# Routed experts on one core: two of eight weight casts per tile go from ScalarE to GpSimd, and one VectorE step moves in its order

## The chip, the cores and the metric

The kernel runs on one core of one Trainium2 chip. The metric is the device time of an execution in microseconds (us). Three runs of the kernel before took 1383.57, 1387.18 and 1389.17 us; the median is 1387.18.

## The reference

The input `x` is 8 x 512 x 256 in float32. A layernorm and an mLSTM-like attention over a context come first, then a mixture of experts. The change touches only the routed experts:

```python
xn = rmsnorm(u, g_routed)                       # u: layernormed tokens, 4096 x 256
h = gelu(einsum('btc,ech->bteh', xn, W1_r) + b1_r)   # 8 experts, 256 -> 1024
routed = einsum('bteh,ehc->btec', h, W2_r) + b2_r    # 1024 -> 256
scores = sigmoid(u @ centroids)
gpk, i_topk = top_k(scores, 2)                  # each token keeps 2 experts
h_r = (gpk / scores.sum(-1) * routed[top 2]).sum()
out = u + h_shared + h_r
```

## The kernel before

The attention, the two shared experts and the routing run first, to about 900 us. They write every token's row, once per chosen expert, into a sorted buffer in HBM (`sorted_tokens`). What follows is the routed part, the last block of the program (L1080 to L1321). It works through NT = 39 tiles of T = 256 token rows; each tile has one expert, whose number is read on the chip.

Full float32 products are made from three passes with a high part and a low part of each operand: `whi` is the weight rounded to the type that TensorE (PE) multiplies, and `wlo = raw - whi`. For tokens it is `xhi`, `xlo` (from the scaled, transposed `xT`), for the hidden values `hhi`, `hlo` (from `hraw`). One tile's weights, W1 and W2, are 4096 numbers in each of 128 partitions. They are split in M = 8 pieces of 512: pieces 0 to 3 are W1, 4 to 7 are W2.

A body is one pass of the loop over tiles. In body n each engine has M = 8 steps m:

- PE: at the start of a body it waits for `xhi`, `xlo` and the four low pieces of W1 of this tile. Up-step m is six matmuls (L1157) into one of four PSUM banks. Behind each stands a down-step of six matmuls (L1137), four steps later than its up-step, so that steps 4 to 7 of a tile's second product fall into the next body. At m = 3 PE transposes the next tile's tokens (L1121).
- ScalarE (ACT): per step one gelu into `hraw` (L1207), per two steps one rounding copy `hhi` (L1212), after m = 4 two scaled outputs `yt` of the tile before (L1193), and in every step the cast of piece m of the next tile, `whi` (L1185).
- VectorE (DVE): per two steps `hlo` (L1274), in every step the low piece `wlo` (L1232) of the next tile, at m = 3 the next tile's `xT` (L1241), at m = 5 `xlo` by `tokens_low` (L1246), at m = 7 the four small steps of `owners` (L1254 to L1260), which give the gates and target rows.
- GpSimd (POOL): `xhi` of the next tile (L1297), then the two indirect transfers that add the tile before to the output (L1306).
- SyncE (SP): the loads of tokens and weights (L1101 to L1109) for a tile two ahead, after the last `wlo` and the `owners` of the tile that used the buffers.

In body 0 the next tile's pieces come two per step, in steps 4 to 7 (`pieces_at`). Every engine runs its own instructions in the written order; semaphores alone tie them together. Where the text says `whi` 6, it means piece 6 of the next tile, and `hraw` 4 the gelu of step 4. The two waits at which the reader should look stand in PE's `body`:

```python
pe.wait_ge(t_xhi, n + 1)
pe.wait_ge(t_xlo, n + 1)
pe.wait_ge(t_wlo, M * n + NP1)
```

Of the kernel before, what the change touches and what calls it, by code (L numbers as in the profile page):

```python
# [19 lines left out]
def xattn_moe_kernel(nc, x, ctxt, ig_w, ig_b, fg_w, fg_b, ln_scale, g_s, W1_s, b1_s, W2_s, b2_s,  # L20
# [9 lines left out]
    M = HID // P  # L30
# [8 lines left out]
    NT = (B * S * TOPK + NE * (T - 1)) // T  # L39
# [20 lines left out]
    with whole:  # L60
# [3 lines left out]
        def sem(name):  # L64
            return whole.enter_context(nc.semaphore(name))
# [973 lines left out]
        PIECE = 2 * WN // M  # L1039
        NP1 = WN // PIECE  # L1040
        gr_col = Cc("gr_col", [P, KD])
        raw = [Cc(f"raw_{i}", [P, 2 * WN]) for i in range(2)]
# [18 lines left out]
        t_w1 = [sem(f"t_w1{i}") for i in range(2)]  # L1061
        t_w2 = [sem(f"t_w2{i}") for i in range(2)]
        t_b1 = [sem(f"t_b1{i}") for i in range(2)]
        t_whi, t_wlo = sem("t_whi"), sem("t_wlo")
        t_tr, t_xraw, t_xhi, t_xlo = sem("t_tr"), sem("t_xraw"), sem("t_xhi"), sem("t_xlo")
        t_up, t_gelu, t_hhi, t_hlo, t_step = (sem(n) for n in ("t_up", "t_gelu", "t_hhi", "t_hlo", "t_step"))
        t_y = sem("t_y")
# [6 lines left out]
        y_bank = [psum[NU + i * YB:NU + (i + 1) * YB] for i in range(2)]  # L1074
        x_bank = psum[6:8]


        XSTEP = 3

# [7 lines left out]
        with nc.Block() as block:  # L1087
# [84 lines left out]
            @block.scalar  # L1172
            def _(sc):
                def weights(n, i, r, m):

                    if m == 0:
                        sc.wait_ge(t_w1[i], 16 * r + 16)
                    if m == NP1:
                        sc.wait_ge(t_w2[i], 16 * r + 16)
                    if n > 1 and m == 0:  # L1180
                        sc.wait_ge(t_up, M * (n - 1))
                    if n > 1 and m == NP1:
                        sc.wait_ge(t_step, M * (n - 1))
                    psl = slice(m * PIECE, (m + 1) * PIECE)
                    nc.scalar.copy(whi[i][:, psl], raw[i][:, psl]).then_inc(t_whi, 1)  # L1185

                def output(n, i, r):
                    sc.wait_ge(t_step, M * n + M)
                    sc.wait_ge(t_meta, n + 1)
                    if n > 1:  # L1190
                        sc.wait_ge(t_acc, 16 * TJ * (n - 1))
                    for j in range(TJ):
                        last = nc.scalar.activation(yt[i][:, j, :], y_bank[i][j * D // 512][:, (j * D) % 512:(j * D) % 512 + D],  # L1193
                                                    ACT.Copy, scale=gate[n % NG][:, j:j + 1])
                    last.then_inc(t_y, 1)

                def body(n, i, r):
                    if n == 0:
                        for m in range(NP1):
                            weights(0, 0, 0, m)  # L1200
                    sc.wait_ge(t_b1[i], 16 * r + 16)
                    for m in range(M):
                        sc.wait_ge(t_up, M * n + m + 1)
                        if not (n == 0 and m < NHB):

                            sc.wait_ge(t_step, M * n + m - NHB + 1)
                        nc.scalar.activation(hraw[:, m % NHB, :], psum[m % NU][:, 0:T], ACT.Gelu,  # L1207
                                             bias=b1[i][:, m:m + 1]).then_inc(t_gelu, 1)
                        if m % 2:
                            h = m % NHB  # L1210
                            sc.wait_ge(t_gelu, M * n + m + 1)
                            nc.scalar.copy(hhi[:, h - 1:h + 1, :], hraw[:, h - 1:h + 1, :]).then_inc(t_hhi, 1)  # L1212
                        if m == LAG and n > 0:
                            output(n - 1, 1 - i, r - 1 + i)
                        if n == 0 and m < NP1:
                            weights(0, 0, 0, NP1 + m)
                        for piece in pieces_at(n, m):
                            weights(n + 1, 1 - i, r + i, piece)
                    if n == NT - 1:
                        output(n, i, r)  # L1220
                for n in range(NT):
                    body(n, n % 2, n // 2)

            @block.vector
            def _(dve):
                dve.wait_ge(s_gr, 16)

                def weights(n, i, m):

                    dve.wait_ge(t_whi, M * n + m + 1)  # L1230
                    psl = slice(m * PIECE, (m + 1) * PIECE)
                    nc.vector.tensor_tensor(wlo[i][:, psl], raw[i][:, psl], whi[i][:, psl].bitcast(fp32),  # L1232
                                            ALU.subtract).then_inc(t_wlo, 1)

                def tokens(n, i):

                    dve.wait_ge(t_tr, n + 1)
                    if n > 0:
                        dve.wait_ge(t_xlo, n)
                    for k in range(KD):  # L1240
                        last = nc.vector.tensor_scalar(xT[:, k, :], x_bank[k][:, 0:T], gr_col[:, k:k + 1], None, ALU.mult)  # L1241
                    last.then_inc(t_xraw, 1)

                def tokens_low(n, i):
                    dve.wait_ge(t_xhi, n + 1)
                    nc.vector.tensor_tensor(xlo[i][:, :, :], xT[:, :, :], xhi[i][:, :, :].bitcast(fp32),  # L1246
                                            ALU.subtract).then_inc(t_xlo, 1)

                def owners(n, i):
                    dve.wait_ge(t_tr, n + 1)  # L1250
                    if n >= NG:
                        dve.wait_ge(t_acc, 16 * TJ * (n - NG + 1))
                    x_, f = xt[i], XW - 1
                    nc.vector.tensor_tensor(gate[n % NG][:, :].unsqueeze(2), x_[:, :, 0:1], x_[:, :, f:f + 1], ALU.add)  # L1254
                    nc.vector.tensor_tensor(tokf[:, :].unsqueeze(2), x_[:, :, 1:2], x_[:, :, f - 1:f], ALU.add).then_inc(t_own, 1)
                    dve.wait_ge(t_own, 2 * n + 1)
                    nc.vector.scalar_tensor_tensor(padf[:, :], tokf[:, :], 0.0, pad_token[:, n, :],
                                                   ALU.is_equal, ALU.mult).then_inc(t_own, 1)
                    dve.wait_ge(t_own, 2 * n + 2)
                    nc.vector.scalar_tensor_tensor(token[n % NG][:, :], tokf[:, :], -1.0, padf[:, :], ALU.add, ALU.add  # L1260
                                                   ).then_inc(t_meta, 1)

                def body(n, i, r):
                    if n == 0:
                        tokens(0, 0)
                        tokens_low(0, 0)
                        for m in range(NP1):
                            weights(0, 0, m)
                        owners(0, 0)
                    for m in range(M):  # L1270
                        if m % 2:
                            h = m % NHB
                            dve.wait_ge(t_hhi, (M * n + m) // 2 + 1)
                            nc.vector.tensor_tensor(hlo[:, h - 1:h + 1, :], hraw[:, h - 1:h + 1, :],  # L1274
                                                    hhi[:, h - 1:h + 1, :].bitcast(fp32), ALU.subtract).then_inc(t_hlo, 1)
                        if n == 0 and m < NP1:
                            weights(0, 0, NP1 + m)
                        if n < NT - 1 and m == XSTEP + 2:
                            tokens_low(n + 1, 1 - i)
                        for piece in pieces_at(n, m):  # L1280
                            weights(n + 1, 1 - i, piece)
                        if n < NT - 1:
                            if m == XSTEP:
                                tokens(n + 1, 1 - i)
                            if m == M - 1:
                                owners(n + 1, 1 - i)
                for n in range(NT):
                    body(n, n % 2, n // 2)

            @block.gpsimd  # L1290
            def _(pool):
                def tokens(n, i):

                    if n > 1:
                        pool.wait_ge(t_up, M * (n - 1))
                    pool.wait_ge(t_xraw, n + 1)
                    nc.gpsimd.tensor_copy(xhi[i][:, :, :], xT[:, :, :]).then_inc(t_xhi, 1)  # L1297
# [12 lines left out]
                def body(n, i, r):  # L1310
                    if n == 0:
                        tokens(0, 0)
                    if n < NT - 1:
                        tokens(n + 1, 1 - i)
                    if n > 0:
                        add_up(n - 1, 1 - i)
                    if n == NT - 1:
                        add_up(n, i)
                for n in range(NT):
                    body(n, n % 2, n // 2)  # L1320
# [26 lines left out]
```

## Time and profile before

| | before |
|---|---|
| median of 3 runs | 1387.18 us |
| profiled execution | 1383.57 us, its span 1381.8 us |
| PE matmul busy | 1151.6 us (83%) |
| VectorE busy | 956.7 us (69%) |
| ScalarE busy | 801.9 us (58%) |
| GpSimd busy | 346.5 us (25%) |
| routed part | from about 900 us to the end |

The profile is one execution, taken by the hardware profiler. Busy time is time in which an engine had an instruction under way; the time of branches, semaphores and DMA issue is not in it. Matmuls overlap each other, and their ends are modelled, so the distance between their starts says more than their length. A share over the whole span mixes stages, so the rows below are of single stretches of the routed part. A wait is idle time of an engine, put down to the event that ended it.

### The profile page before, as it was taken

How to read it: one execution, taken by the hardware profiler on the slowest of the kernel's cores; microseconds unless marked ns; L12 is line 12 of the kernel's file. 1: busy time of each engine (PE TensorE's matmuls, PEld its weight loads, DVE VectorE, ACT ScalarE, POOL GpSimd, SP SyncE). 2: the span in 40 equal slices, each digit the busy share in tenths (PEclk: the TensorE clock that was granted, in tenths of full speed). 3: DMA queues.
4: the chain of work that ended last, by engine and by line, in shares of the span. 5: the costliest groups of instructions: out<-in, count | busy, mean ns of one | idle time of the engine just before them, and what ended most of it. 6: DMA issues, size and time to landing. Idle time of an engine off the chain costs nothing. (4 is left out here: it accounts for less than half of the span.)

```text
span 1381.8 us, 21817 instructions
## 1 busy us (share of the span) xinstructions
PE 1151.6 (83%) x7861; PEld 1004.9 (73%) x7861; DVE 956.7 (69%) x2351; ACT 801.9 (58%) x1376; POOL 346.5 (25%) x319
## 2 busy tenths in 40 slices
PE   0263698798797897897898988859999999999996
PEld 0141577577585676676676677759999999999996
DVE  2357558659569568567667564358888888888883
ACT  2111345455355544554553534359999999999995
POOL 2412122132041041041031201003333333333332
PEclk9987799999899999999998999979999999999998
DMA  4799930001000000011010001078888888888882
GB/s 130 214 271 268 290 107 31 31 32 31 31 32 31 31 32 31 31 50 35 14 43 16 24 8 35 13 233 233 227 229 227 227 227 230 229 230 229 228 229 27
DMA packets 172559, 168.05 MB, mean 122 GB/s; under 512 B 48362, under 2 KB 159860, under 8 KB 172452
## 3 DMA queue, kind: packets, MB, share of 16 engines
q1 hardware_dynamic: 120884, 109.43, 25.5%
q10 hardware_dynamic: 37264, 38.54, 10.8%
q0 software_dynamic: 14304, 18.69, 8.2%
q8 instruction: 63, 1.03, 0.3%
q14 instruction: 44, 0.36, 0.1%
HBM read 109.42 MB, written 57.22 MB: 121 GB/s over the span
## 5 line engine op out<-in xcount | busy, mean ns | idle before, releaser
L1232 DVE TENSOR_TENSOR wlo<-raw,whi 128x512 fp32r<-128x512 f32 x312 | 220.2, 718 | 19.2 <-ACT whi L1185 15.0
L1185 ACT CAST whi<-raw 128x512 fp32r<-128x512 f32 x312 | 191.2, 615 | 15.4 <-DMA raw<-in_L_ffn_W_r_dram 15.2
L523 ACT ACTIVATE shared_hraw<-bank,b1s 128x512 f32<-128x512 f32 x128 | 88.0, 688 | 182.4 <-PE bank L988 175.3
L973 PE MATMUL bank<-whs,shared_hhi 128*128 128x256 f32 x512 | 150.8, 295 | 45.5 <-DVE shared_hlo L727 45.5
L1157 PE MATMUL bank<-xhi,whi 128*128 128x256 f32 x624 | 176.5, 283 | 6.6 <-DVE wlo L1232 6.6
L1137 PE MATMUL bank<-whi,hhi 128*128 128x256 f32 x624 | 177.3, 284 | 0.0
L1157 PE MATMUL bank<-xlo,whi 128*128 128x256 f32 x624 | 175.6, 281 | 0.0
L1157 PE MATMUL bank<-xhi,wlo 128*128 128x256 f32 x624 | 175.6, 281 | 0.0
L1137 PE MATMUL bank<-whi,hlo 128*128 128x256 f32 x624 | 173.3, 278 | 0.0
L1137 PE MATMUL bank<-wlo,hhi 128*128 128x256 f32 x624 | 173.2, 278 | 0.0
L1207 ACT ACTIVATE hraw<-bank,b 128x256 f32<-128x256 f32 x312 | 148.3, 475 | 34.5 <-PE bank L1157 32.7
L727 DVE TENSOR_TENSOR shared_hlo<-shared_hraw,shared_hhi 128x512 fp32r<-128x512 f32 x128 | 89.9, 706 | 112.7 <-ACT shared_hhi L526 107.6
L458 POOL DMA_INDIRECT sorted_tokens<-rowbuf,slots x64 | 66.3, 1036 | 374.3 <-DVEq L808 357.2
L973 PE MATMUL bank<-wls,shared_hhi 128*128 128x256 f32 x512 | 147.5, 288 | 0.0
L973 PE MATMUL bank<-whs,shared_hlo 128*128 128x256 f32 x512 | 147.1, 287 | 0.0
L1274 DVE TENSOR_TENSOR hlo<-hraw,hhi 128x512 fp32r<-128x512 f32 x156 | 108.0, 692 | 53.2 <-ACT hhi L1212 47.5
L973 PEld LDWEIGHTS bank<-whs,shared_hhi 128*128 128x128 f32 x512 | 101.1, 197 | 58.5 <-DVE shared_hlo L727 54.0
L1306 POOL DMA_INDIRECT out_dram<-yt,token x78 | 134.5, 1724 | 29.2 <-issue 18.5
L988 PE MATMUL bank<-xhs,whs 128*128 128x512 f32 x256 | 117.8, 460 | 17.7 <-DVE xls L746 11.8
L1157 PEld LDWEIGHTS bank<-xhi,whi 128*128 128x128 f32 x624 | 118.9, 191 | 7.1 <-issue 7.1
L1157 PEld LDWEIGHTS bank<-xlo,whi 128*128 128x128 f32 x624 | 118.3, 190 | 0.0
L1157 PEld LDWEIGHTS bank<-xhi,wlo 128*128 128x128 f32 x624 | 118.3, 190 | 0.0
(247 smaller groups left out, 2670.7 us busy)
## 6 DMA issues: line engine op xcount, KB each, us to landing
raw<-in_L_ffn_W_r_dram SPq DMA_DIRECT2D x78, 1024.0 KB, 5.4
sorted_tokens<-base ACTq DMA_DIRECT2D x1, 33540.0 KB, 137.2
xt<-sorted_tokens SPq DMA_DIRECT2D x39, 260.0 KB, 2.9
big<-in_L_ffn_W_s_dram SPq DMA_DIRECT2D x4, 1024.0 KB
xb<-in_x_dram SPq DMA_DIRECT2D x8, 512.0 KB, 4.6
cb<-in_ctx_dram SPq DMA_DIRECT2D x8, 512.0 KB, 3.5
xr<-in_x_dram SPq DMA_DIRECT2D x8, 512.0 KB, 3.6
out_dram<-base ACTq DMA_DIRECT2D x8, 512.0 KB, 2.9
```

What stands on the lines that cost most here:

```text
L458: nc.gpsimd.indirect_dma_start(out=xs_pairs, out_offset=bass.IndirectOffsetOnAxis(ap=slots[:, k, j:j + 1], axis=0), in_=rowbuf[:, j, 2 * k ...
L523: nc.scalar.activation(hraw[:, k % NHB, :], up_bank[k % 2][:, :], ACT.Gelu, bias=b1s[:, k // M, k % M:k % M + 1]).then_inc(gelu_done, 1)
L727: tt(hlo[:, k % NHB, :], hraw[:, k % NHB, :], hhi[:, k % NHB, :].bitcast(fp32), ALU.subtract).then_inc(hlo_ready, 1)
L973: last = mm(down_bank[j // 2][:, (j % 2) * D:(j % 2 + 1) * D], h[:, k % NHB, j * P:(j + 1) * P], w[:, e, wsl], start=k == 0 and t == 0 and ...
L988: last = mm(up_bank[k % 2][:, :], w[:, e, wsl], x_[:, c, :], start=c == 0 and t == 0, stop=c == KD - 1 and t == 2)
L1137: last = nc.tensor.matmul(y_bank[i][j * D // 512][:, (j * D) % 512:(j * D) % 512 + D], l[:, h, j * P:(j + 1) * P], w[i][:, wsl], start=m = ...
L1157: last = nc.tensor.matmul(ub[:, 0:T], w[i][:, wsl], x_[i][:, k, :], start=k == 0 and t == 0, stop=k == KD - 1 and t == 2)
L1185: nc.scalar.copy(whi[i][:, psl], raw[i][:, psl]).then_inc(t_whi, 1)
L1207: nc.scalar.activation(hraw[:, m % NHB, :], psum[m % NU][:, 0:T], ACT.Gelu, bias=b1[i][:, m:m + 1]).then_inc(t_gelu, 1)
L1232: nc.vector.tensor_tensor(wlo[i][:, psl], raw[i][:, psl], whi[i][:, psl].bitcast(fp32), ALU.subtract).then_inc(t_wlo, 1)
L1274: nc.vector.tensor_tensor(hlo[:, h - 1:h + 1, :], hraw[:, h - 1:h + 1, :], hhi[:, h - 1:h + 1, :].bitcast(fp32), ALU.subtract).then_inc(t_ ...
L1306: nc.gpsimd.indirect_dma_start(out=out_r, out_offset=bass.IndirectOffsetOnAxis(ap=token[n % NG][:, j:j + 1], axis=0), in_=yt[i][:, j, :], ...
```

## The change

Pieces 3 and 7 of each tile (`BY_POOL`) are no longer cast by ScalarE but copied by GpSimd, from the same `raw` to the same `whi`, with a semaphore of their own (`t_wpool`). Of the next tile's two, GpSimd copies piece 3 ahead of `xhi`, and piece 7 behind the indirect transfers. In body 0 it also copies both of the first tile. VectorE waits for the new semaphore where it makes the low pieces 3 and 7. Besides, `tokens_low` moves on VectorE from step 5, where it stood ahead of the pieces, to step 6, behind them.

```diff
-        t_whi, t_wlo = sem("t_whi"), sem("t_wlo")
+        t_whi, t_wpool, t_wlo = sem("t_whi"), sem("t_wpool"), sem("t_wlo")
+        BY_POOL = (3, 7)
...
@@ ScalarE, weights
                     if n > 1 and m == NP1:
                         sc.wait_ge(t_step, M * (n - 1))
+                    if m in BY_POOL:
+                        return
                     psl = slice(m * PIECE, (m + 1) * PIECE)
                     nc.scalar.copy(whi[i][:, psl], raw[i][:, psl]).then_inc(t_whi, 1)
...
@@ VectorE, weights
-                    dve.wait_ge(t_whi, M * n + m + 1)
+                    if m in BY_POOL:
+                        dve.wait_ge(t_wpool, len(BY_POOL) * n + BY_POOL.index(m) + 1)
+                    else:
+                        dve.wait_ge(t_whi, (M - len(BY_POOL)) * n + m + 1 - sum(q < m for q in BY_POOL))
...
@@ VectorE, body
-                        if n < NT - 1 and m == XSTEP + 2:
-                            tokens_low(n + 1, 1 - i)
                         for piece in pieces_at(n, m):
                             weights(n + 1, 1 - i, piece)
                         if n < NT - 1:
                             if m == XSTEP:
                                 tokens(n + 1, 1 - i)
+                            if m == M - 2:
+                                tokens_low(n + 1, 1 - i)
                             if m == M - 1:
                                 owners(n + 1, 1 - i)
...
@@ GpSimd
+                def weights(n, i, r, m):
+                    pool.wait_ge(t_w1[i] if m < NP1 else t_w2[i], 16 * r + 16)
+                    if n > 1:
+                        pool.wait_ge(t_up if m < NP1 else t_step, M * (n - 1))
+                    psl = slice(m * PIECE, (m + 1) * PIECE)
+                    nc.gpsimd.tensor_copy(whi[i][:, psl], raw[i][:, psl]).then_inc(t_wpool, 1)
...
                 def body(n, i, r):
                     if n == 0:
                         tokens(0, 0)
+                        weights(0, 0, 0, BY_POOL[0])
+                        weights(0, 0, 0, BY_POOL[1])
                     if n < NT - 1:
+                        weights(n + 1, 1 - i, r + i, BY_POOL[0])
                         tokens(n + 1, 1 - i)
                     if n > 0:
                         add_up(n - 1, 1 - i)
-                    if n == NT - 1:
+                    if n < NT - 1:
+                        weights(n + 1, 1 - i, r + i, BY_POOL[1])
+                    else:
                         add_up(n, i)
```

VectorE in the kernel before, from step 4 of a body in the routed part (`wlo` of step 4, `hlo` of step 5) to its end:

```order
L1232 TENSOR_TENSOR wlo<-raw,whi 128x512
L1274 TENSOR_TENSOR hlo<-hraw,hhi 128x512
L1246 TENSOR_TENSOR xlo<-xT,xhi 128x512
L1232 TENSOR_TENSOR wlo<-raw,whi 128x512 x2
L1274 TENSOR_TENSOR hlo<-hraw,hhi 128x512
L1232 TENSOR_TENSOR wlo<-raw,whi 128x512
```

The same place in the changed kernel, where line numbers are a few higher:

```order
L1239 TENSOR_TENSOR wlo<-raw,whi 128x512
L1281 TENSOR_TENSOR hlo<-hraw,hhi 128x512
L1239 TENSOR_TENSOR wlo<-raw,whi 128x512 x2
L1253 TENSOR_TENSOR xlo<-xT,xhi 128x512
L1281 TENSOR_TENSOR hlo<-hraw,hhi 128x512
L1239 TENSOR_TENSOR wlo<-raw,whi 128x512
```

`xlo` has moved behind the low pieces 5 and 6; all else on VectorE stands as before.

GpSimd in the kernel before, from the first indirect transfers of the routed part on:

```order
L1306 DMA out_dram<-yt,token 4096x256 x2
L1297 CAST xhi<-xT 128x512
L1306 DMA out_dram<-yt,token 4096x256 x2
L1297 CAST xhi<-xT 128x512
L1306 DMA out_dram<-yt,token 4096x256 x2
```

The changed kernel from the `xhi` ahead of the first transfers:

```order
L1311 CAST xhi<-xT 128x512
L1320 DMA out_dram<-yt,token 4096x256 x2
L1304 CAST whi<-raw 128x512 x2
L1311 CAST xhi<-xT 128x512
L1320 DMA out_dram<-yt,token 4096x256 x2
L1304 CAST whi<-raw 128x512 x2
```

Between the transfers of one body and the `xhi` of the next now stand two copies: piece 7 for the next tile, and piece 3 for the one after.

## Rows read from the trace of the kernel before

**Rows 1.** The page: busy time and share of the span of each engine.

```profile
PE 1151.6 (83%) x7861; PEld 1004.9 (73%) x7861; DVE 956.7 (69%) x2351; ACT 801.9 (58%) x1376; POOL 346.5 (25%) x319
```

**Rows 2.** Stretches: length, busy us (instructions) of PE, PEld, DVE, ACT, POOL; clock, DMA.

```profile
820.00:830.00 10.00, 8.46 (x62) 7.58 (x60) 6.31 (x24) 3.69 (x6) 0.00 (x0) 1.00 0.00 0
340.00:350.00 10.00, 6.96 (x40) 6.29 (x39) 9.74 (x26) 2.90 (x4) 5.15 (x6) 0.78 0.00 0
1000.00:1050.00 50.00, 50.00 (x433) 50.00 (x432) 42.24 (x81) 45.98 (x95) 16.34 (x12) 1.00 0.87 233
```

**Rows 3.** Waits, 1000 to 1300 us: who for whom, us in total, times, longest.

```profile
DVE hlo L1274 <- ACT hhi L1212: 27.8, 53, 0.7
ACT hraw L1207 <- PE bank L1157: 18.2, 77, 0.3
```

**Rows 4.** Timeline of PE: start us, length us; a body's start, and the next one's.

```profile
1100.96 0.28 PE L1157 MATMUL bank<-xhi,whi 128*128 128x256 f32 x1
...
1112.44 0.28 PE L1137 MATMUL bank<-whi,hlo 128*128 128x256 f32 x1
1112.55 0.28 PE L1157 MATMUL bank<-xhi,whi 128*128 128x256 f32 x1
```

**Rows 5.** Timeline of DVE, 1109 to 1122 us; in brackets the idle time before.

```profile
1109.62 0.95 DVE L1232 TENSOR_TENSOR wlo<-raw,whi 128x512 fp32r<-128x512 f32 x1 [0.34 <-ACT whi L1185]
1110.65 0.69 DVE L1274 TENSOR_TENSOR hlo<-hraw,hhi 128x512 fp32r<-128x512 f32 x1
1111.26 0.68 DVE L1246 TENSOR_TENSOR xlo<-xT,xhi 128x512 fp32r<-128x512 f32 x1
1111.86 1.29 DVE L1232 TENSOR_TENSOR wlo<-raw,whi 128x512 fp32r<-128x512 f32 x2
...
1113.84 0.69 DVE L1232 TENSOR_TENSOR wlo<-raw,whi 128x512 fp32r<-128x512 f32 x1
...
1116.03 0.69 DVE L1274 TENSOR_TENSOR hlo<-hraw,hhi 128x512 fp32r<-128x512 f32 x1 [0.36 <-ACT hhi L1212]
...
1118.82 0.69 DVE L1274 TENSOR_TENSOR hlo<-hraw,hhi 128x512 fp32r<-128x512 f32 x1 [0.70 <-ACT hhi L1212]
...
1121.25 0.69 DVE L1232 TENSOR_TENSOR wlo<-raw,whi 128x512 fp32r<-128x512 f32 x1 [0.35 <-ACT whi L1185]
```

**Rows 6.** Timeline of ACT, 1107 to 1114 us, the steps 4 to 6 of a body.

```profile
1107.88 0.48 ACT L1207 ACTIVATE hraw<-bank,b 128x256 f32<-128x256 f32 x1 [0.18 <-PE bank L1157]
1108.25 0.83 ACT L1193 ACTIVATE yt<-bank,gate 128x256 f32<-128x256 f32 x2
1108.96 0.63 ACT L1185 CAST whi<-raw 128x512 fp32r<-128x512 f32 x1
...
1111.41 0.61 ACT L1185 CAST whi<-raw 128x512 fp32r<-128x512 f32 x1
...
1114.00 0.61 ACT L1185 CAST whi<-raw 128x512 fp32r<-128x512 f32 x1
```

**Rows 7.** Timeline of DVE and of PE around the start of the second body.

```profile
925.07 2.48 DVE L1232 TENSOR_TENSOR wlo<-raw,whi 128x512 fp32r<-128x512 f32 x4
...
926.60 0.36 PE L1157 MATMUL bank<-xhi,whi 128*128 128x256 f32 x1 [1.49 <-DVE wlo L1232]
926.80 0.28 PE L1157 MATMUL bank<-xlo,whi 128*128 128x256 f32 x1
```

**Rows 8.** Groups, 1000 to 1300 us: count, busy us, mean ns, idle before.

```profile
L1185 ACT CAST whi<-raw 128x512 fp32r<-128x512 f32 x208 | 127.9, 615 | 0.0
```

**Rows 9.** Timeline of POOL, 1109 to 1122 us.

```profile
1109.42 0.61 POOL L1297 CAST xhi<-xT 128x512 fp32r<-128x512 f32 x1 [7.06 <-DVE xT L1241]
...
1112.32 1.64 POOL L1306 DMA_INDIRECT out_dram<-yt,token  x1 [0.30 <-issue]
1121.33 1.09 POOL L1297 CAST xhi<-xT 128x512 fp32r<-128x512 f32 x1 [7.37 <-DVE xT L1241]
```

**Rows 10.** Queue of SP, and the time to landing of `raw`, 1100 to 1140 us.

```profile
1104.23 0.37 SPq L1102 DMA_DIRECT2D raw<-in_L_ffn_W_r_dram  x1
...
DMA to landing us min/median/max: 5.0/5.7/6.3
```

## The prediction

> **What bounds the kernel now.** I read the page first, then stretches, waits and last one tile's rows on each engine, because a share of busy time does not say which result comes last. The page gives PE 83%, DVE 69%, ACT 58%, POOL 25% of 1381.8 us [rows 1]; these are means over unlike stages. Of 50 us in the middle of the routed part PE is busy for all 50, at a granted clock of 1.00 (2.4 GHz), ACT for 45.98, DVE for 42.24, POOL for 16.34 [rows 2]. Over 300 us the waits list has no wait of PE; ACT waits for PE before `hraw` 77 times, and DVE for ACT's `hhi` 53 times [rows 3]. So the routed part runs at PE's pace: the bodies of two tiles begin 11.59 us apart (1100.96 and 1112.55), and the last matmul of one starts 0.11 us before the first of the next [rows 4]. Work taken from ACT gives nothing by itself. What can cost time is whatever PE needs at the start of a body and gets later than now.
>
> That is `xlo`. PE waits for it ahead of the first matmul of a tile. DVE makes it from 1111.26 to 1111.94, 0.61 us before PE starts at 1112.55 [rows 4, 5]. The case turns on whether those 0.61 us suffice.
>
> **The move of `tokens_low`.** It leaves its place ahead of low pieces 5 and 6 and goes behind piece 6. Three links follow.
>
> First, when is `whi` piece 6 there? ACT starts `hraw` 4 at 1107.88, after a wait of 0.18 for PE, and then runs without a wait: two `yt`, `whi` 4, `hraw` 5, `hhi` 5, `whi` 5, `hraw` 6, and `whi` 6 from 1111.41 to 1112.02 [rows 6]. None of these nine instructions is removed: POOL gets pieces 3 and 7. Piece 3 lies ahead of the wait for PE, and its going only makes that wait longer. So `whi` 6 ends at 1112.02 as before.
>
> Second, DVE. It starts a low piece 0.03 us after its high piece is there (`whi` 4: 1108.96 + 0.63 = 1109.59; `wlo` 4 at 1109.62) [rows 5, 6], so `wlo` 6 at 1112.05. One such step starts 0.60 us behind another (1111.26, 1111.86) [rows 5], so `xlo` starts at 1112.65 and ends, 0.68 later, at 1113.33. Piece 5, ahead of these (`hlo` 5 starts at 1110.65, so `wlo` 5 at 1111.25), is in time.
>
> Third, PE. The nearest row of a wait of PE for DVE at the full clock is the start of the second body. Four low pieces run from 925.07 on, and the second, which PE wants, ends near 925.07 + 0.60 + 0.68 = 926.35; the first matmul starts at 926.60, 0.25 later, and the one behind it after 0.20, not 0.12, which is 0.08 more [rows 7]. So PE starts at 1113.58 instead of 1112.55 and falls back 0.08 more: 1.11 us per tile.
>
> The loss repeats. The chain begins anew from up-step 4 of each body, which stands at a fixed distance from PE's own start, so nothing catches it up. There are 39 tiles, so 38 such starts. The first differs, since in body 0 two pieces are cast per step and PE's gate was low piece 3. With `xlo` moved out from ahead of them, the four pieces begin 0.60 earlier, and `xlo` follows at 925.07 + 3 x 0.60 = 926.87, ends at 927.55, and PE starts at 927.80 instead of 926.60: 1.20. Together 37 x 1.11 + 1.20 = 42.3 us. The lower bound takes no time from DVE to PE and no refilling: 1113.33 - 1112.55 = 0.78, so 37 x 0.78 + 1.20 = 30.1. I take 42.3, as a row shows both parts.
>
> **The casts taken from ACT.** Two of eight per tile, 78 in all, 615 ns each [rows 8]. They lie beside PE's unbroken 50 of 50 us [rows 2], and ACT's waits for PE grow by what goes: 0. If PE's cover were gone, their start-to-start of about 0.52 twice a tile would be worth 1.0 us each; that is the last rival below.
>
> **The casts given to POOL.** POOL's cast of the same 128x512 takes 0.61 us (`xhi`), or 1.09 where a step of DVE is under way (1121.33, DVE at 1121.25). The other way round DVE's `wlo` took 0.95 and not 0.69 (at 1109.62, POOL at 1109.42) [rows 5, 9]. A collision thus costs DVE 0.26 us or POOL 0.48. Piece 3 of the next tile is copied long before its reader. Piece 7 stands behind two indirect transfers, the second from 1112.32 to 1113.96; with the 0.30 that lies between the two it runs from 1114.26 to 1114.87 [rows 9]. DVE would want it at about 1113.86 (`xlo`, then `hlo` 7, then `wlo` 7 at 1113.84 before), so DVE waits 1.0 us for POOL. Queued behind it on DVE are the four small steps of `owners`, low piece 0 and `hlo` 1 of the next body; behind `owners` waits SP with its next loads. But the next body is itself 1.03 later, and DVE has waits of 0.36 and 0.70 before its next two `hlo` [rows 5]: the delay is gone before the next `xT`. SP's weight load, issued at 1104.23, lands 5.0 to 6.3 us later, by 1110.5, and ACT first casts from it at 1114.00, with 3.5 us of room [rows 6, 10]. Cost 0; bounds 0 and one collision per tile on the chain, 37 x 0.26 = 9.6.
> At the start POOL copies pieces 3 and 7 of the first tile while DVE makes the four low pieces for which PE waits: one collision, 0.3, at most two. Below 0 it can't be, as DVE's four steps in a row, and not ACT, pace that start.
>
> The Trainium skill (SBUF — State Buffer, "Who interferes with whom") says that a VectorE instruction with two SBUF inputs and a GpSimd instruction that reads SBUF shut each other out, the first comer holding the shared read interface throughout. By it the `wlo` of 1109.62, against a cast that ends at 1110.03, would end at 1110.72; the trace has 1110.57, the same kind of stall, 0.15 us milder. By this rule too the sum stays, as no cast of POOL's falls on `wlo` 6 or `xlo`.
>
> **Sum.** 42.3 + 0.3 = 42.6 us. The profiled execution took 1383.57 (its span of 1381.8 and 1.8 around it): 1426.2. The median of the three runs is 3.6 above that execution; the same sum on it gives 1429.8. I say 1429.
>
> **Rivals.**
> *A smaller stall.* If the 0.52 of piece 3 do reach `whi` 6, PE loses 0.59 per tile: 37 x 0.59 + 1.5 = 23, so 1410. Against it stands the 0.18 wait for PE before `hraw` 4 [rows 6]; for it, that this wait is short, and any lag of ACT's would end it.
> *Collisions on the chain.* If POOL drifts so late that its copies meet `wlo` 6 and `xlo`, 9.6 more: 1439. Against it: its casts end at 1110.03 and begin again at 1114.26, outside 1112.05 to 1113.33.
> *The clock.* PE would be idle some 0.9 us of every 12.7. A stretch with 8.46 of 10 us busy keeps 1.00, one with 6.96 has 0.78 [rows 2], and 93% is on the good side. If one body in ten ran at 1.2 GHz all the same, 37 x 0.1 x 11.6 = 43 more: 1472.
> The Trainium skill (TensorE: Matmul & The Clock Gate, "HAM oscillation — how this bites in real kernels") warns of waits that come back every round and throttle the engine each time; here the gap of 1.49 us before 926.60 is followed by matmuls at full pitch [rows 7].
> *No change.* If `xlo` is hidden after all, since the records put PE's start or `whi` 6 wrong by 0.8 us: 1387. Against it: the one wait stands ahead of all matmuls of the tile, and the starts come from one clock.
> *Faster, ACT the bound.* ACT is busy 45.98 of 50 us, and PE's 433 matmuls in 50 us have a mean distance of 0.1155 [rows 2] where single ones show 0.11 [rows 4]. If PE's unbroken row hid short waits for ACT, a freed ACT would give back up to 96 x 0.0055 = 0.53 per tile, 37 x 0.53 = 20: 1367. It decides only if `xlo` is hidden too. Against it: ACT's own 77 waits for PE.
>
> **Chances.** Forecast 0.70; smaller stall 0.10; collisions 0.06; clock 0.04; no change 0.06; faster 0.04. The range covers the first three and the bound of 30.1, with the spread of the runs: 1406 to 1443. Slower by over 0.5% (about what these runs can tell from no change, 7 us) 0.90, within it 0.06, faster 0.04.
>
> **What the profile would show.** The routed part gains a wait of PE for DVE's `xlo`, some 37 times, 0.8 to 1.0 us each; bodies lie 12.6 to 12.7 us apart; PE is busy some 46 of 50 us at clock 1.00. `wlo` 6 starts 0.03 after `whi` 6, which ends 4.1 after `hraw` 4 begins. DVE waits near 1 us for POOL's `whi` before `wlo` 7, with no wait of PE behind it. I am wrong if PE has no such wait, if `whi` 6 comes earlier behind `hraw` 4, or if PE's wait leads back to POOL.

## The result, and the profile after

The changed kernel took 1426.32 us (median of 4 runs, 1425.01 to 1428.15) against 1388.18 of the kernel before (1383.57 to 1392.09): a ratio of 1.0277, with a 95% interval of 1.0243 to 1.0311. It is 38.1 us slower. The forecast was 1429, range 1406 to 1443.

The stretch that answers to the last row of [rows 2], from the same view of the kernel after (length, busy us and instructions of PE, PEld, DVE, ACT, POOL, granted clock, share and GB/s of DMA):

```profile
1000.00:1050.00 50.00, 47.11 (x399) 46.42 (x398) 45.65 (x77) 38.83 (x81) 23.45 (x20) 1.00 0.79 212
```

PE does 399 matmuls where it did 433, at the same clock of 1.00. ScalarE has lost 7.15 us of work and GpSimd has gained 7.11. These are more than the casts alone, and their likeness is chance: the loop is also slower, so ScalarE does less in 50 us, and GpSimd's copies take longer than ScalarE's casts did (below). VectorE is busy 3.4 us longer although it does less of its list.

The waits of the kernel after, 1000 to 1300 us, beside [rows 3]:

```profile
ACT hraw L1211 <- PE bank L1159: 62.5, 94, 1.6
PEld bank L1159 <- issue: 21.5, 24, 0.9
PE bank L1159 <- issue: 17.3, 24, 0.7
DVE hlo L1281 <- ACT hhi L1216: 11.6, 24, 0.5
```

Before, PE had no wait here. Now it has 24 in 300 us, one per body, 0.72 us each. The view does not name their releaser ("issue"). The timelines do. DVE's, from `wlo` 4 of a body to `wlo` 0 of the next, which answers to [rows 5]:

```profile
1105.65 0.95 DVE L1239 TENSOR_TENSOR wlo<-raw,whi 128x512 fp32r<-128x512 f32 x1 [0.34 <-ACT whi L1189]
1106.68 0.69 DVE L1281 TENSOR_TENSOR hlo<-hraw,hhi 128x512 fp32r<-128x512 f32 x1
1107.29 1.49 DVE L1239 TENSOR_TENSOR wlo<-raw,whi 128x512 fp32r<-128x512 f32 x2
1108.69 0.68 DVE L1253 TENSOR_TENSOR xlo<-xT,xhi 128x512 fp32r<-128x512 f32 x1
1109.30 2.09 DVE L1281 TENSOR_TENSOR hlo<-hraw,hhi 128x512 fp32r<-128x512 f32 x1
1111.31 1.08 DVE L1239 TENSOR_TENSOR wlo<-raw,whi 128x512 fp32r<-128x512 f32 x1
...
1112.85 0.68 DVE L1239 TENSOR_TENSOR wlo<-raw,whi 128x512 fp32r<-128x512 f32 x1
```

ACT's, beside [rows 6], and PE's body starts, beside [rows 4]:

```profile
1103.91 0.48 ACT L1211 ACTIVATE hraw<-bank,b 128x256 f32<-128x256 f32 x1 [0.71 <-PE bank L1159]
...
1107.44 0.61 ACT L1189 CAST whi<-raw 128x512 fp32r<-128x512 f32 x1
...
1109.48 0.36 PE L1159 MATMUL bank<-xhi,whi 128*128 128x256 f32 x1 [0.72 <-issue]
...
1122.07 0.36 PE L1159 MATMUL bank<-xhi,whi 128*128 128x256 f32 x1 [0.72 <-issue]
```

Read in order: `hraw` 4 starts at 1103.91, `whi` 6 ends at 1108.05; the pair of `wlo` (5 and 6) ends at 1108.78, so its second, at 0.69 us, starts at 1108.09; `xlo` runs 1108.69 to 1109.37; PE starts at 1109.48. The next body starts 12.59 us later, where it was 11.59.

The profiled execution took 1426.37 us, its span 1424.5, 42.7 more than the span before. By the starts of PE's transposes in the two traces: 5.0 us arise before the routed part, in code that is the same (first transpose at 912.41 and not 907.37); 1.7 in the first two bodies (25.91 and 24.22); 36 bodies go from 11.617 to 12.583 us, 34.8; and 1.2 lie behind the last transpose, where one more body starts. The routed part itself is thus 37.7 us longer, near the 38.1 of the medians.

### The profile page after: what moved, and what is told of

Read it like the earlier page. It is cut to its first block and busy times, and to the rows that moved or that the text cites. A ratio compares the mean times of both kernels' runs of the same rounds, so it can differ in the third digit from the quotient of the medians.

```text
span 1424.5 us, 21891 instructions
## 1 busy us (share of the span) xinstructions
PE 1163.4 (82%) x7861; PEld 1006.7 (71%) x7861; DVE 1016.5 (71%) x2351; ACT 765.0 (54%) x1298; POOL 417.9 (29%) x397
## 5 line engine op out<-in xcount | busy, mean ns | idle before, releaser
L1239 DVE TENSOR_TENSOR wlo<-raw,whi 128x512 fp32r<-128x512 f32 x312 | 234.6, 764 | 20.7 <-ACT whi L1189 14.6
L1281 DVE TENSOR_TENSOR hlo<-hraw,hhi 128x512 fp32r<-128x512 f32 x156 | 157.7, 1011 | 29.2 <-ACT hhi L1216 26.1
L1189 ACT CAST whi<-raw 128x512 fp32r<-128x512 f32 x234 | 143.5, 615 | 15.1 <-DMA raw<-in_L_ffn_W_r_dram 15.1
L1320 POOL DMA_INDIRECT out_dram<-yt,token x78 | 141.8, 1818 | 28.9 <-PE bank L1159 10.7
```

What stands on the lines that cost most here:

```text
L1320: nc.gpsimd.indirect_dma_start(out=out_r, out_offset=bass.IndirectOffsetOnAxis(ap=token[n % NG][:, j:j + 1], axis=0), in_=yt[i][:, j, :], ...
```

## The experiments

My theory was that the late `xlo` is the whole loss. The rivals were that GpSimd's copies share in it, by collisions or by a late piece, and that ScalarE had been the bound. Seven kernels, each timed against the kernel before on the same chip. "Bodies" are mean distances between PE's transposes, bodies 7 to 38, in the profiled execution.

| kernel | us | before | ratio (95%) | bodies |
|---|---|---|---|---|
| changed kernel | 1426.32 | 1388.18 | 1.0277 (1.0243 to 1.0311) | 12.58 |
| e1_casts_only | 1391.50 | 1387.54 | 1.0030 (1.0017 to 1.0044) | 11.72 |
| e2_order_only | 1422.80 | 1387.54 | 1.0255 (1.0227 to 1.0284) | 12.57 |
| e3_between | 1394.30 | 1387.54 | 1.0050 (1.0030 to 1.0070) | 11.78 |
| e4_xlo_passes_last | 1404.62 | 1387.54 | 1.0131 (1.0102 to 1.0161) | 12.10 |
| e5_pieces_3_5 | 1416.83 | 1386.42 | 1.0218 (1.0193 to 1.0244) | 12.39 |
| e6_piece_7_first | 1386.78 | 1386.42 | 1.0000 (0.9987 to 1.0013) | 11.62 |
| e7_three_pieces | 1425.72 | 1386.42 | 1.0273 (1.0248 to 1.0298) | 12.76 |

**The two halves of the change.** e2_order_only is the kernel before with the move alone:

```diff
-                        if n < NT - 1 and m == XSTEP + 2:
-                            tokens_low(n + 1, 1 - i)
...
+                            if m == M - 2:
+                                tokens_low(n + 1, 1 - i)
```

> The kernel before with one edit: xlo moves from step 5 to step 6, behind low piece 6; all casts stay on ScalarE. Theory: whi 6 ends as before, so PE waits for xlo in each of 38 body starts, bodies 12.59 us apart, 1388 + 37 x 0.97 + 1 = 1425 us; hlo of step 7 takes 0.69 us and not 2.09, since no copy of GpSimd's lies beside it. Rival (copies and collisions share in the loss): under 1415. Rival (the copies relieve the chain): above 1430.

It cost 35.3 us of the 38.1. The same PE waits are there, and DVE's `hlo` has its usual length. Waits and groups of e2_order_only, 1000 to 1300 us:

```profile
PE bank L1157 <- issue: 17.2, 24, 0.7
...
L1274 DVE TENSOR_TENSOR hlo<-hraw,hhi 128x512 fp32r<-128x512 f32 x95 | 65.6, 691 | 37.4 <-ACT hhi L1212 35.5
```

So the move does nearly all of it, with every cast still on ScalarE. The 2.8 us between the two lie within the intervals, and the bodies are alike (12.57 and 12.58), so no share of the copies is shown. e1_casts_only is the other half, the changed kernel with that move undone:

```diff
+                        if n < NT - 1 and m == XSTEP + 2:
+                            tokens_low(n + 1, 1 - i)
...
-                            if m == M - 2:
-                                tokens_low(n + 1, 1 - i)
```

> The change without its move: GpSimd copies pieces 3 and 7 as in the changed kernel, but VectorE makes xlo at step 5 ahead of the low pieces, as before. Theory (the late xlo is the whole loss): the casts are hidden, 1388 us, within 5; bodies 11.6 us apart, no PE wait in the routed part. Rival (the copies' collisions with VectorE cost PE time): in the changed kernel VectorE is busy 45.7 of 50 us, that is 11.5 us per body of 12.59, against 9.8 per body of 11.6 before; put into a body of 11.6 that is 99%, so VectorE would set the pace and the bodies be 11.7 to 12.0 us apart, 1392 to 1403 us. Rival (the loss is all the copies'): 1425.

1391.50 us lies within the theory's 5, but the ratio excludes 1, and the rival's lowest value, 1392, is nearer. Neither was right. VectorE did not set the pace throughout: behind the second body, 31 bodies in a row are 11.60 to 11.62 us long, then come one of 12.02 and four of 12.33 to 12.37. They make up 3.4 us (12.02 + 12.36 + 12.33 + 12.37 + 12.33 - 5 x 11.61), near the 4.0 of the medians; this is one execution, and the rhythm of the ten timed ones (1387.94 to 1393.36) is not on record. GpSimd, then DVE, each from the usual rhythm over the body of 1289, where it breaks, to the slow one (timelines of e1_casts_only):

```profile
1278.62 1.83 POOL L1320 DMA_INDIRECT out_dram<-yt,token  x1 [0.16 <-issue]
...
1289.10 0.97 POOL L1311 CAST xhi<-xT 128x512 fp32r<-128x512 f32 x1 [5.62 <-DVE xT L1248]
1290.62 2.04 POOL L1320 DMA_INDIRECT out_dram<-yt,token  x1 [0.55 <-issue]
...
1301.42 1.54 POOL L1311 CAST xhi<-xT 128x512 fp32r<-128x512 f32 x1 [5.62 <-DVE xT L1248]
1303.12 2.00 POOL L1320 DMA_INDIRECT out_dram<-yt,token  x1 [0.16 <-PE bank L1159]
...
1282.96 1.08 DVE L1239 TENSOR_TENSOR wlo<-raw,whi 128x512 fp32r<-128x512 f32 x1 [1.37 <-POOL whi L1304]
...
1289.94 0.69 DVE L1281 TENSOR_TENSOR hlo<-hraw,hhi 128x512 fp32r<-128x512 f32 x1 [0.34 <-ACT hhi L1216]
1290.55 0.68 DVE L1253 TENSOR_TENSOR xlo<-xT,xhi 128x512 fp32r<-128x512 f32 x1
...
1295.29 1.07 DVE L1239 TENSOR_TENSOR wlo<-raw,whi 128x512 fp32r<-128x512 f32 x1 [2.08 <-POOL whi L1304]
...
1303.00 0.69 DVE L1253 TENSOR_TENSOR xlo<-xT,xhi 128x512 fp32r<-128x512 f32 x1 [0.51 <-POOL xhi L1311]
```

In the usual rhythm DVE already waits 1.37 us for piece 7 in each body, and PE does not feel it. Then one transfer began 0.55 us behind `xhi` instead of 0.16 (why is not shown), and piece 7 came later; DVE waited 2.08 us for it and then ran without a gap, where it had had one of 0.34 ahead of `hlo` 5. GpSimd's next `xhi`, which works against DVE's steps, took 1.54 us and not 0.97; `xlo` waited 0.51 for it, PE was late with it, and so were the transfers and piece 7. From there the loop kept itself going to the last body.

**How much lateness costs what.** e3_between has `xlo` one place later than before, not two. The edit is the kernel before with:

```diff
-                        if n < NT - 1 and m == XSTEP + 2:
-                            tokens_low(n + 1, 1 - i)
...
+                            if m == XSTEP + 2:
+                                tokens_low(n + 1, 1 - i)
```

> The kernel before, xlo one place later only: behind low piece 5, ahead of low piece 6. Theory: xlo starts 0.60 us later than before (1111.86 in place of 1111.26), ends at 1112.54, and with the 0.11 us that the changed kernel shows from xlo's end to the first matmul PE starts at 1112.65 in place of 1112.55, and 0.08 for the refilling: 0.18 per body, 37 x 0.18 = 7, 1395 us; bodies 11.7 to 11.8 us apart. Rival (any xlo late enough to be waited for costs a fixed restart of about 1 us): 1425. Rival (0.6 us of slack holds): 1388.

Measured: 6.8 us, bodies 11.78, 0.16 above 11.62. `xlo` and the start of a body in e3_between, by the timelines of DVE and PE:

```profile
1107.72 0.68 DVE L1246 TENSOR_TENSOR xlo<-xT,xhi 128x512 fp32r<-128x512 f32 x1
...
1108.31 0.28 PE L1137 MATMUL bank<-whi,hlo 128*128 128x256 f32 x1
1108.51 0.36 PE L1157 MATMUL bank<-xhi,whi 128*128 128x256 f32 x1
1108.70 0.28 PE L1157 MATMUL bank<-xlo,whi 128*128 128x256 f32 x1
```

PE starts 0.11 us after `xlo` ends, as in the changed kernel, and 0.20 after its last matmul, where 0.12 is usual; the matmul behind comes after 0.19. So each body loses 0.08 by the wait and 0.07 by the refilling. The loss is the lateness beyond the slack plus that small refilling, not a fixed restart of 1 us.

**What PE waits for.** e4_xlo_passes_last is the changed kernel, with up-step 0 written so:

```diff
-                    pe.wait_ge(t_xlo, n + 1)
...
+                        if m == 0:
+                            pe.wait_ge(t_xlo, n + 1)
+                            for k in range(KD):
+                                last = nc.tensor.matmul(ub[:, 0:T], whi[i][:, k * HID:k * HID + P], xlo[i][:, k, :],
+                                                        start=False, stop=k == KD - 1)
```

> The changed kernel, but in up-step 0 of each body PE runs the four matmuls that need no xlo first and waits for xlo only ahead of the two that do. Theory: PE's stall is a wait for xlo alone, so four matmuls of 0.116 us, 0.46 us, move ahead of it: bodies 12.59 - 0.46 = 12.1 us apart, 1426 - 37 x 0.46 = 1409 us. Rival (PE waits at the body's start for a low weight piece or for xhi, delayed by GpSimd's copies): no gain, 1426.

1404.62 us: 17.1 above before in place of 38.1, bodies 0.48 shorter where four matmuls are 0.46. Here the waits, 1000 to 1300 us, name the releaser:

```profile
PE bank L1163 <- DVE xlo L1257: 4.7, 23, 0.2
```

L1163 is the pair of matmuls that read `xlo`. That settles what the unnamed waits of the changed kernel are. The gain is a little larger than expected (21 us for 17). The bodies give 36 x 0.48 = 17.3 of it; the rest lies within the intervals of the two medians.

**The chain over `whi` 6.** e5_pieces_3_5 is the changed kernel with `BY_POOL = (3, 5)` and both copies ahead of `xhi`:

```diff
-        BY_POOL = (3, 7)
+        BY_POOL = (3, 5)
...
                         weights(n + 1, 1 - i, r + i, BY_POOL[0])
+                        weights(n + 1, 1 - i, r + i, BY_POOL[1])
                         tokens(n + 1, 1 - i)
...
-                    if n < NT - 1:
-                        weights(n + 1, 1 - i, r + i, BY_POOL[1])
-                    else:
+                    if n == NT - 1:
```

> The changed kernel with pieces 3 and 5 on GpSimd in place of 3 and 7, both copied ahead of xhi; xlo stays behind low piece 6. Piece 5 lies inside ScalarE's chain from hraw 4 to whi 6. Theory (the chain over whi 6 sets PE's start): whi 6 ends 0.38 us earlier (hraw 6 then waits for PE's up-step 6), VectorE can use 0.2 of it (wlo 6 starts 0.60 behind wlo 5 and not 0.8), so bodies 12.58 - 0.20 = 12.38 us apart, 1426 - 37 x 0.20 = 1419 us. Rival (which pieces go makes no difference to xlo): 1426. Rival (the whole 0.52 us of a cast is gained): 1407.

Bodies of 12.39 (12.38 expected), 1416.83 us. `hraw` 4, `whi` 6 and the start of PE, by the timelines of ACT and PE in e5_pieces_3_5:

```profile
1110.56 0.47 ACT L1211 ACTIVATE hraw<-bank,b 128x256 f32<-128x256 f32 x1 [0.71 <-PE bank L1159]
...
1113.73 0.61 ACT L1189 CAST whi<-raw 128x512 fp32r<-128x512 f32 x1
...
1115.94 0.36 PE L1159 MATMUL bank<-xhi,whi 128*128 128x256 f32 x1 [0.52 <-issue]
```

From the start of `hraw` 4, `whi` 6 now ends after 3.78 us and not 4.14, and PE starts after 5.38 and not 5.57. Taking pieces 3 and 7 off ScalarE left the bodies as they were (12.58 beside 12.57 in e2_order_only); taking piece 5, a cast inside the chain, moves `xlo`, by what VectorE can use of it.

**Is piece 7's place the cause of e1's excess?** e6_piece_7_first is e1_casts_only with the last two edits above (`BY_POOL` stays 3 and 7).

> As e1_casts_only (casts on GpSimd, xlo at step 5), but GpSimd copies piece 7 ahead of xhi, beside piece 3, and no longer behind the indirect transfers. Theory: e1's excess of 4 us is a rhythm of 12.35 us per body that five bodies near its end fall into: piece 7 late from GpSimd, VectorE then without a gap, so that GpSimd's xhi is held up (1.54 us in place of 0.97), so xlo, the transfers and piece 7 late again. With piece 7 ahead that loop is cut: VectorE never waits for GpSimd before wlo, all bodies 11.61 us apart, 1388 us, at most 2 us above the kernel before, what the start of the part costs. Rival (the excess is the price of any copy on GpSimd): 1392 as in e1. Rival (a faster fill): 1385.

1386.78 us over 12 runs against 1386.42, ratio 1.0000 (0.9987 to 1.0013), and all 36 bodies behind the second are 11.61 or 11.62 us long. DVE's waits for GpSimd are gone, though its collisions are not. From the groups of e6_piece_7_first, 1000 to 1300 us:

```profile
L1239 DVE TENSOR_TENSOR wlo<-raw,whi 128x512 fp32r<-128x512 f32 x208 | 166.5, 822 | 0.0
```

`wlo` takes 822 ns where it took 718 in the kernel before, and nothing of it reaches PE. With two casts fewer on ScalarE the kernel is as fast as before and no faster, in its bodies and in its median: ScalarE was no bound.

**Does the slow rhythm come by lack of gaps?** e7_three_pieces is e1_casts_only with `BY_POOL = (2, 3, 7)`, pieces 2 and 3 ahead of `xhi`, 7 behind the transfers:

```diff
-        BY_POOL = (3, 7)
+        BY_POOL = (2, 3, 7)
...
-                        weights(n + 1, 1 - i, r + i, BY_POOL[0])
+                        for q in BY_POOL[:-1]:
+                            weights(n + 1, 1 - i, r + i, q)
...
```

> As e1_casts_only, but GpSimd copies pieces 2, 3 and 7 (2 and 3 ahead of xhi, 7 behind the transfers). Theory (the second rhythm begins when VectorE has no gap left between low piece 7 and xT): a third copy meets VectorE's stream each body, so the slow rhythm of 12.35 us or more is there from the first bodies on: 37 x 0.74 = 27 us, 1415 us, and VectorE waits for xhi before xlo in nearly every body. Rival (collisions cost PE only by chance, late in the run): 1390 to 1394.

The third and fourth bodies are 11.64 and 11.62, the fifth 12.04, and all behind it 12.73 to 12.79: 1425.72 us, worse than the 1415 expected, since the rhythm is 12.76 and not 12.35. Waits of e7_three_pieces, 1000 to 1300 us:

```profile
DVE wlo L1239 <- POOL whi L1304: 49.2, 23, 2.2
...
DVE xlo L1253 <- POOL xhi L1311: 12.2, 24, 0.5
...
PE bank L1159 <- issue: 11.4, 24, 0.5
```

All three links of the loop are there in each body, with `xlo` at its old place. A loss as large as the change's is to be had without the move, by copies alone.

No version beat the kernel before; the best, e6_piece_7_first, equals it.

## Why the prediction was right, and where it was not

**The bound.** Right. PE paced the routed part, and ScalarE's relief was worth nothing: e6_piece_7_first is the clean test, 1.0000 (0.9987 to 1.0013).

**First link, `whi` 6 as before.** Right: it ended 4.14 us after `hraw` 4 began, before 4.14 too (1107.88 to 1112.02) [rows 6]. ScalarE's wait for PE ahead of `hraw` 4 grew from 0.18 to 0.71, as the removed cast of piece 3 made it (in e2_order_only, with that cast, it is 0.18 or 0.19). e5_pieces_3_5 shows the reverse case, 0.20 us per body as worked out.

**Second link, `xlo`.** Right within 0.02: `wlo` 6 started 0.04 after `whi` 6, and `xlo` ended 1.32 us after `whi` 6 (1.31 forecast).

**Third link, from `xlo` to PE.** This term of the sum was mis-sized. I took 0.25 us from [rows 7]. The changed kernel shows 1109.48 - 1109.37 = 0.11. So a body loses 0.97 us, not 1.11, and 37 x 0.14 = 5.2 us of the forecast were too much; the routed part was 37.7 us longer, where the sum said 42.6. PE's wait is 0.72 us and not 0.8 to 1.0, the bodies are 12.58 us and not 12.6 to 12.7, and PE is busy 47.11 of 50 us and not 46. The total looks nearer than that (1429 for 1426.32): the medians differ by 38.1, 4.5 less than the sum, but the kernel before came out at 1388.18 in the comparison and not at 1387.18, and 1429.8 had been rounded down. Against the profiled execution the forecast of 1426.2 is hit almost exactly by 1426.37, but by chance: 5.0 us of that execution come from ahead of the routed part. The row behind the 0.25 was a wait for another result, `wlo`, and there the figure repeats, while a wait for `xlo` at the same place, the start of the second body, takes 0.10. Timelines of e6_piece_7_first (two of the low pieces, the second of them the awaited one), then of the kernel after:

```profile
923.44 1.28 DVE L1239 TENSOR_TENSOR wlo<-raw,whi 128x512 fp32r<-128x512 f32 x2
924.98 0.36 PE L1159 MATMUL bank<-xhi,whi 128*128 128x256 f32 x1 [2.68 <-DVE wlo L1239]
...
932.54 0.68 DVE L1253 TENSOR_TENSOR xlo<-xT,xhi 128x512 fp32r<-128x512 f32 x1
933.32 0.36 PE L1159 MATMUL bank<-xhi,whi 128*128 128x256 f32 x1 [2.68 <-DVE xlo L1253]
```

From `wlo`'s end at 924.72 it is 0.26 us, from `xlo`'s at 933.22 it is 0.10. Why the two differ stays open. The refilling was there, 0.07 (1109.48 to 1109.67, in place of 0.12).

**Repeats in each body.** Right: 36 bodies of 12.56 to 12.60. The first one's extra was 14.48 - 13.02 = 1.46 for 1.20, the loss at the start 0.22 for 0.3.

**The collisions.** The cost to the sum, 0, held in the changed kernel, but the price per collision was mis-sized, and its form was another one. I expected DVE to wait 1.0 us for piece 7 ahead of `wlo` 7. The kernel after has no such wait; `hlo` 7 takes 2.09 us instead of 0.69 and `wlo` 7 1.08. GpSimd's two copies run beside them (groups of the kernel after, 1000 to 1300 us, and its timeline):

```profile
L1304 POOL CAST whi<-raw 128x512 fp32r<-128x512 f32 x48 | 52.7, 1413 | 0.0
...
1109.63 2.21 POOL L1304 CAST whi<-raw 128x512 fp32r<-128x512 f32 x2
```

That is 1.40 + 0.39 us of DVE per body, not 0.26, and 1.4 us per copy where `xhi` alone takes 0.61. It was covered: DVE still waits 0.47 before the `hlo` ahead of `xT` (11.6 us, 24 times, in the waits above). The Trainium skill (SBUF — State Buffer, "Who interferes with whom") says that such a pair shut each other out, by an exclusive lock in which the order of issue decides who blocks. The trace agrees that they hold each other off, but not that the first comer goes free: `hlo` began at 1109.30, ahead of the first copy at 1109.63, and was the one stretched from 0.69 to 2.09 us.

**The rival of collisions on the chain** got 0.06, with the copies' distance from `wlo` 6 as the argument against it. That looked at the wrong meeting. Its true form is GpSimd's `xhi`, not its weight copies, held up by a DVE without gaps. It sleeps in e1_casts_only, shows in five bodies there, and rules e7_three_pieces. In the changed kernel `xlo` stands so late (1108.69) that a `xhi` of 1.54 us from 1105.44 on would not have delayed it.

**The clock** stayed at 1.00 in all stretches from 950 us to 1400 us with a PE gap in each body, as forecast. The argument by the busy share of a stretch was weak all the same, as the last section shows: in e6_piece_7_first PE was busy in all 5 us from 925 to 930 us, at a granted clock of 0.66.

## What to carry to other kernels

Before moving a step in an in-order queue, find who needs its result first, and set the slack there against the steps it is moved past and the waits that these bring: here 0.61 us, of which 0.50 could be used, against a chain that ends 1.4 later, worth 37 us; an engine's share of busy time told nothing of it. Relief of ScalarE, which was not the bound, gave nothing. A helper engine that both feeds another and collides with it can have two rhythms, so look at each round of the loop, not at the mean; put its early work ahead of its slow transfers.

## What the runs showed that I had not expected

The time of the part ahead of the change varies: the first transpose of the routed part starts between 905.20 and 912.41 us in the nine profiled executions, with the same code ahead of it. A single profile cannot place a loss of 5 us by its span; distances between repeats, which agree to about 0.05 us in each steady rhythm, can.

The clock after the start differed between executions. PE waits at the start of the second body, for 1.5 to 3.3 us (in e4_xlo_passes_last in two parts, 1.25 and 1.05). In the kernel before (1.49 us) and the changed kernel (2.68 us) matmuls at 2.4 GHz followed, at a granted clock of 1.00. In all seven experiments, with waits of 2.08 us in e3_between up to 3.25 us in e2_order_only, some of the matmuls behind ran at 1.2 GHz, and the granted clock of the next stretches was below 1.00. The wait of e6_piece_7_first is as long as the changed kernel's, 2.68 us, so its length alone does not decide; what does is not shown. Timelines of PE of e1_casts_only, whose first matmul is slow already, and stretches of e1_casts_only, of e6_piece_7_first and of the kernel after, with their clock:

```profile
930.19 0.53 PE L1159 MATMUL bank<-xhi,whi 128*128 128x256 f32 x1 [2.93 <-DVE wlo L1239]
...
930.00:935.00 5.00, 4.81 (x28) 4.84 (x29) 4.27 (x10) 1.81 (x4) 0.70 (x1) 0.66 0.69 186
925.00:930.00 5.00, 5.00 (x29) 5.00 (x30) 4.22 (x10) 2.17 (x5) 0.84 (x1) 0.66 0.83 248
935.00:940.00 5.00, 5.00 (x45) 5.00 (x45) 3.84 (x10) 3.93 (x8) 0.53 (x1) 1.00 0.63 179
```

It costs 1.5 us once: from the first matmul of the second body to its transposes it is 6.49 to 6.56 us in six of the seven experiments (the seventh, e4_xlo_passes_last, waits inside this stretch) and 5.0 in the two others. In the profiled execution of e6_piece_7_first the routed part is 2.3 us longer than in the kernel before, 1.5 of it by this, although its bodies are alike; its median does not show it.
